# One index-plane product of each permutation unit, moved from VectorE to GpSimd between its gathers

## What was changed

The upper plane of units of chunks 1 to 4 is multiplied on GpSimd, in the order of its gathers: unit u of chunk k+1 stands ahead of the ring wait of group `u * 16 // 20 + 3` of pass k, and waits for that unit's one-hots. VectorE keeps both products for chunk 0. TensorE now waits for GpSimd's count in every chunk.

```diff
+LAG = 3
...
+            def upper(k, u):
+
+                e, at = slice(0, EP), slice(u * PW, u * PW + PW)
+                pool.wait_ge(s_q, unit_base[k] + u + 1)
+                pool.tensor_tensor(ohi[e, u % PR, P:2 * P, :], ohq[e, u % PR],
+                                   hi[e, at].unsqueeze(1).to_broadcast([EP, P, PW]), ALU.mult).then_inc(s_pp, 1)
             for n in range(2 * K):
...
                     if t % W == 0:
+                        if n < K - 1:
+                            for u in range(units[k + 1]):
+                                if u * TURN // MIX + LAG == g:
+                                    upper(k + 1, u)
                         wait(pool, s_mm, g_free[n][g])
...
                 dve.wait_ge(s_q, made)
-                dve.tensor_tensor(ohi[e, n, 0:P, :], ohq[e, n], each(lo), ALU.mult)
-                dve.tensor_tensor(ohi[e, n, P:2 * P, :], ohq[e, n], each(hi), ALU.mult).then_inc(s_pd, 1)
+                ins = dve.tensor_tensor(ohi[e, n, 0:P, :], ohq[e, n], each(lo), ALU.mult)
+                if k == 0:
+                    ins = dve.tensor_tensor(ohi[e, n, P:2 * P, :], ohq[e, n], each(hi), ALU.mult)
+                ins.then_inc(s_pd, 1)
...
-                if k == 0:
-                    pe.wait_ge(s_pp, i + h + 1)
+                pe.wait_ge(s_pp, unit_base[k] + i + h + 1)
```

More of the change, by code:

```diff
@@ L61 @@
 MIX = 20
+LAG = 3
 KEEP = 4
 GROUPS = [-(-t // W) for t in TG]
+assert all((c // PW - 1) * TURN // MIX + LAG < g for c, g in zip(CHUNKS[1:], GROUPS))
 SLOT0 = [sum(GROUPS[:k]) % GR for k in range(K)]
```

## The program it belongs to

```python
h = emb
acc = emb
for _ in range(LAYERS):                      # 2
    h = jax.ops.segment_sum(adj_val[:, None] * h[adj_col], adj_row, num_segments=N)
    acc = acc + h
graph_item_embs = acc / (LAYERS + 1)
...
scores = select @ _l2norm(graph_item_embs).T
```

## The kernel as it stood

| | us |
|---|---|
| median of 3 runs (4504.44 to 4516.64) | 4508.85 |
| profiled execution | 4549.31 |
| its span | 4547.6 |
| VectorE busy in the span | 3392.0 (75%) |
| TensorE busy | 3202.9 (70%) |
| GpSimd busy | 2882.5 (63%) |
| ScalarE busy | 1531.2 (34%) |

### Its profile

The page is one execution under the profiler, slowest core; times in us unless marked ns, Lnnn a source line. Parts: engine busy times, 40 slices in busy tenths (PEclk is TensorE's granted clock), DMA queues, the critical chain, the costliest instruction groups (busy, mean ns, idle before and its releaser), DMA issues.

```text
span 4547.6 us, 84478 instructions
## 1 busy us (share of the span) xinstructions
PE 3202.9 (70%) x20531; PEld 2744.1 (60%) x20532; DVE 3392.0 (75%) x10502; ACT 1531.2 (34%) x4534; POOL 2882.5 (63%) x2829
## 2 busy tenths in 40 slices
PE   4959957994998599665455655656666564669798
PEld 3849956884887499655455555555556553335454
DVE  7979987998898799765766876867758656446565
ACT  3949915970894299000000000000000004435453
POOL 2465774678277647777377767677777763766640
PEclk9979988997999799987777987978878877788889
DMA  0011120111012111242332212122222213898973
GB/s 9 0 28 36 49 55 15 40 49 44 19 49 51 30 27 49 61 106 53 95 92 53 52 48 52 46 52 53 53 52 53 52 48 78 51 100 129 114 122 146
DMA packets 150465, 263.01 MB, mean 58 GB/s; under 512 B 48559, under 2 KB 101086, under 8 KB 145086
## 3 DMA queue, kind: packets, MB, share of 16 engines
q0 software_dynamic: 88000, 180.40, 23.0%
q1 hardware_dynamic: 62206, 79.56, 4.9%
HBM read 195.73 MB, written 64.05 MB: 57 GB/s over the span
## 4 chain that ended last, share of the span: by engine, by line
DVE 27%; PE 23%; issue 20%; POOL 17%; DMA 7%; DVEq 6%; ACT 0%; SPq 0%; ACTq 0%; POOLq 0%
POOL arena L519 14%; PE ps_app L1058 11%; DVE arena L726 9%; DMA scores<-arena 5%; DVE arena L694 5%; POOL arena L535 3%; PE ps_val L1021 3%; DVE arena L586 3%; DVE arena L651 2%; PE ps_rank L996 2%; PE ps_idx L1018 2%; DVEq L694 2%; PE ps_app L1100 2%; DVE arena L656 2%; DVEq L700 2%
## 5 line engine op out<-in xcount | busy, mean ns | idle before, releaser
L1058 PE MATMUL ps_app<-arena 128*128 x11520 | 1725.7, 312 | 878.0 <-DVE arena L694 272.4
L1058 PEld LDWEIGHTS ps_app<-arena 128*128 128x128 f32 x11520 | 1603.0, 222 | 994.0 <-issue 991.9
L519 POOL DMA_INDIRECT arena<-in_emb,arena x1175 | 1286.2, 1095 | 636.5 <-issue 347.9
L726 DVE TENSOR_TENSOR arena<-arena,ps_app 128x256 f32 x2880 | 1196.7, 416 | 585.1 <-PE ps_app L1058 556.4
L519 POOL DMA_INDIRECT arena<-h_rows,arena x1175 | 1120.1, 953 | 450.4 <-issue 346.4
L694 DVE TENSOR_SCALAR arena<-iota_r,arena 128x256 f32<-128x256 f32 x2880 | 1205.8, 420 | 116.1 <-issue 104.4
L1201 ACT ACTIVATE arena<-arena 125x128 bf16<-125x128 bf16 x3360 | 1072.3, 569 | 109.5 <-DVE arena L649 108.9
L1225 ACT ACTIVATE arena<-arena 128x128 f32 x70 | 20.6, 296 | 1960.2 <-ACTq L1218 1958.9
L1021 PE MATMUL ps_val<-arena 125*128 125x288 bf16 x3600 | 642.2, 287 | 0.0
L535 POOL DMA_INDIRECT arena<-combined_rows,idx x400 | 389.6, 974 | 271.4 <-issue 117.4
L1018 PE MATMUL ps_idx<-arena 125*128 125x288 bf16 x2400 | 496.7, 288 | 27.5 <-ACT arena L1201 26.4
(11 more groups left out here) (181 smaller groups left out, 2298.8 us busy)
## 6 DMA issues: line engine op xcount, KB each, us to landing
scores<-arena SPq DMA_DIRECT2D x32, 1280.0 KB, 9.4
arena<-in_emb,arena POOLq DMA_INDIRECT x1175
arena<-h_rows,arena POOLq DMA_INDIRECT x1175
scores<-arena SPq DMA_DIRECT2D x8, 1130.5 KB, 20.1
arena<-combined_rows,idx POOLq DMA_INDIRECT x400, 12.0
h_rows<-arena SPq DMA_DIRECT2D x1, 6272.0 KB, 23.6
combined_rows<-arena SPq DMA_DIRECT2D x7, 896.0 KB, 8.6
arena<-in_emb SPq DMA_DIRECT2D x6, 896.0 KB
```

The source lines that it names most:

```text
L519: pool.indirect_dma_start(out=gath[:, at:at + D], out_offset=None, in_=table[:, :], in_offset=bass.IndirectOffsetOnAxis(ap=idx_s[:, TG0[k] ...
L726: ins = dve.tensor_tensor(part, part, ps_app[n][:, u, :], ALU.add)
L1058: ins = pe.matmul(ps_app[b][:, u, r * P:r * P + P], hot[:, b, u, r * P:r * P + P], gath[:, bass.ds(offs[u], D)], start=True, stop=True)
```

## Timing with the edit

The kernel now needs 5.0% more time.

The change made the kernel slower: 4736.76 us against 4512.75, both medians of four runs, a ratio of 1.0498 (95% interval 1.0483 to 1.0512).

What follows compares the result with a forecast made beforehand. GpSimd was taken to set the pace of four layer 1 passes: 285 us of gathers plus 70 of products, 355 instead of 290, +65 us each, +260 in all, giving 4770 us, range 4710 to 4835.

Steps and rivals of the forecast that it cites:

- GpSimd's time from the start of a pass: Layer 1, each of four passes: gathers and moved products in series on GpSimd take 355 us instead of 290, +65 us.
- the 60 products: Moved products on GpSimd in one pass: 1.17 us each, 70 us, in series with the gathers.
- the 223 gathers with their gaps: GpSimd's 56 groups of gathers left from the start of a pass: 1.28 us each, 285 us.
- the gathers might shorten: GpSimd's gathers in layer 1: may get a little shorter with fewer VectorE products against them; no size given.
- Only 3 groups of gathers can be fetched ahead of a pass: Boundary between passes: GpSimd waits for next-chunk units from group 3, so its idle time moves ahead of work done earlier before.
- VectorE's saving brings nothing while GpSimd sets the pace: Layer 1: VectorE loses 240 products of 0.417 us, 100 us, but this does not shorten the time.
- The strongest way to the other side: Rival: early groups not needed, products fit GpSimd's idle 76 us, VectorE gives back 100 us: about 4410 us; faster given 4%.

## Review

### Why the prediction was right, and where its sum was off

The main cause of the 224 us is that GpSimd became the engine that sets the length of four passes: 240 products of 1.05 us each stand in series with its gathers, and it had no time for them. It shows in the kernel after, where GpSimd is busy or in the gap before a gather for 279.3 of 280 us of a pass. It shows as well where each product was replaced by a spare gather of like length and VectorE kept its work: 4843 us, 6.5% over the kernel before. With the waits for VectorE's one-hots alone and no product it was 0.35%. Layer 1 is 215 us longer in the traces; where the other 9 us of the medians lie is not shown.

*GpSimd's time from the start of a pass was to be 355 us instead of 290, 65 more.* The mechanism held; both sizes were off. From VectorE's first one-hots of pass 2 (1166.41 before, 1268.41 after) to the end of the pass's last gather it was 293.6 us before and 347.6 after. The term that was mis-sized is the 60 products: 63.1 us, 1.05 each, not 70 at 1.17, a price set from another product of 1.127 us. The rest, the 223 gathers with their gaps, took 284.5 us, where 285 were forecast. The time before was 3.6 us longer than the 290. So the step was 54 us and not 65, and the distance from pass 2 to pass 3 grew by just that, from 411.9 to 465.6 us (four passes: 215 us in layer 1). That the gathers might shorten came true as well: from group 16 of pass 2 on one took GpSimd 1.03 us before (176.0 us for 171) and 0.98 after (168.3). Fewer products on VectorE are not the reason: it was 0.98 too where spare gathers stood in place of the products and VectorE did all of its own (168.4).

*Only 3 groups of gathers can be fetched ahead of a pass, where it had been 16.* That happened: three groups, then 103.5 us of idle time where pass 3 starts. But the lost fetch costs little in itself: the idle time only moved, from behind the first 16 groups to the front. With the waits kept and the products taken away, 223 gathers ended 299.6 us after the start of pass 2, where 171 gathers, after a wait for buffers to come free, had ended after 293.6, and the kernel took 4563 us against 4543. The loss of 224 us needs the products.

*VectorE's saving brings nothing while GpSimd sets the pace.* True for the time, but the reason was incomplete: there was no saving. VectorE gave up 240 products of 0.417 us, 100 us, and its busy time rose by 103 us, because a product on GpSimd holds up the VectorE instruction beside it: 203 us for 240 products, 0.85 us each. The one-hots of the rows, from 420 to 470 ns on average, are 145 us of it. The trace of the kernel before has this price already, in the sorting of chunk 0, where GpSimd does 60 products and VectorE four one-hots for each (line 651, up to 257 us):

```profile
L651 DVE TENSOR_SCALAR arena<-iota_t,arena x240: 280/286/1081, 92.0 to 247.4; 125x288 bf16<-125x288 bf16 x120
```

Beside each of the 60 products one of the four took 0.78 to 0.80 us more than the median of 286 ns: almost twice what VectorE would give up.

*The strongest way to the other side: the products fit into GpSimd's idle 76 us a pass and VectorE gives back its 100 us, for about 4410 us.* A part of it was run: with the first 18 products of each chunk in that idle time and the rest on VectorE the kernel took 4592 us, 84 more than one with the same loop written out and no product moved (4508). With a product beside them, four one-hots of a unit took 1.70 us instead of 0.90, while the product given up was worth 0.34, by the time from its start to that of the next instruction. Of the 84 us, 30.5 are one wait of TensorE in the first pass, where the products stood behind the first 16 groups. In each of the other three passes the stretch from the first one-hots to the last gather was 8 to 11 us longer: moved work that fits into idle time still lost here. With all 240 products on GpSimd but the first 16 groups fetched early the time was the same as with the change, 4.9% over the kernel before: in pass 2 VectorE was busy for 70.6 of the first 73 us, and GpSimd set the pace behind them.

What the hold-up alone would cost with all 240 products, were GpSimd never short of time, was not run; with 18 products the first stretch of pass 2 took 9.4 us longer, and that is all that is shown.

### What to carry to other kernels

Before work is moved to an engine with idle time, look at where the idle time stands: GpSimd idled 76 us at one place of a pass, and in the rest of pass 2 it waited 1.9 us for free buffers. Before the change TensorE waited 0.7 us for a gather in that pass; after it, 46 us for GpSimd's products in 280 us. Sum the receiving engine's work from the point where it can start to the point where others need its last result; 63 us of products onto 285 us of gathers made 348 us of a stretch that had taken 294. And price a move between VectorE and GpSimd by what a like product on GpSimd does to the VectorE instructions beside it, which a trace can show ahead of the change, and not only by the instruction that VectorE loses.

### What the runs showed of the hardware that was not expected

A product on GpSimd held up a one-hot of VectorE for about the product's own length. In the run with 18 products in idle time a unit's one-hots took 286 ns in the median and up to 1172, against 307 at most where no product was moved. In the kernel after, a row one-hot that takes 0.40 us alone took 1.84 beside the product that ended at 1387.05 us, as the timelines of GpSimd and VectorE show:

```profile
1386.00 1.05 POOL L514 TENSOR_TENSOR arena<-arena 125x512 f16<-125x512 bf16 x1
```

```profile
1384.72 0.40 DVE L709 TENSOR_SCALAR arena<-iota_r,arena 128x256 f32<-128x256 f32 x1
1385.05 0.41 DVE L741 TENSOR_TENSOR arena<-arena,ps_app 128x256 f32 x1
1385.38 1.84 DVE L709 TENSOR_SCALAR arena<-iota_r,arena 128x256 f32<-128x256 f32 x1
1387.14 0.41 DVE L741 TENSOR_TENSOR arena<-arena,ps_app 128x256 f32 x1
```

The longest row one-hot, 2496 ns, stood beside two products in a row (653 was the longest before). The products themselves were not held up: the longest of the 240 took 1152 ns, at a median of 1052. The additions to the accumulator, with one operand in PSUM, never showed it: their longest of 2880 in the kernel after took 423 ns. Nor did gathers do this to the row one-hots: with 240 spare gathers in place of the products they stayed at 419 ns.

The Trainium skill, page "SBUF — State Buffer", section "Who interferes with whom", says of GpSimd and a VectorE instruction in a two-port mode, on the port pair that the two share: "Whoever issues first gets the shared pair for the whole instruction; the other **fully blocks**". The trace agrees with the block: the one-hot's 1172 ns are its 290 and most of the product's 1040. It does not bear out the order: the row one-hot above starts 0.62 us ahead of the product in the trace, and it was the one held up. That the one-hots ran in such a mode, no run here shows.
